# Terms of the gated long convolution laid side by side, and the skip weight folded into the first tap

## The chip, the cores and the metric

One core of a Trainium2 chip runs the whole kernel in one launch. The metric is the device time of one execution in microseconds (us), taken as the median over several runs. TensorE (PE) multiplies matrices, VectorE (DVE), ScalarE (ACT) and GpSimd (POOL) work element by element, and SyncE (SP) issues DMA transfers. Each engine runs its own instruction stream in order, and the streams meet only at semaphores.

## The reference

A decoder block in fp32 on x of 8 x 256 x 512: causal attention with 16 heads and linear position biases, then a gated long convolution (called the mixer here), then a mixture of 8 experts of which each token uses two. Only the mixer matters here:

```python
# k = v = ctx, q = layernorm(x); 32 heads of head_dim 8; L = 512 positions along the feature axis
kv = einsum('bhil,bhjl->bijhl', k_, v_)
y = causal_convolution(kv, ssm_kernel[h])        # by FFT in the reference, along l
out = y + kv * D[None, None, None, :, None]      # skip weight, one per head
out = einsum('bijhl,bhil->bjhl', out, q_)        # eight terms i for each output j
```

For each of the 32 mixer heads, each output j is the sum over i of eight terms q_i times the filtered product of channels i and j. The skip weight D adds the unfiltered product.

## The kernel before

**Layout.** Positions of the feature axis lie on the 128 partitions, in 4 chunks (EC) for 8 batch entries (B), so every mixer array has EC * B = 32 groups n in its free dimension. Since the product of channels i and j is symmetric, only DIAGS = 5 cyclic diagonals of the 8 x 8 table are computed: PAIRS = 40 columns for each n, with entry (d, i) standing for channels i and i + d. The other MIRROR = 3 diagonals are the mirror images of diagonals 1 to 3.

**Stages.** The attention stage ends near 414 us, the mixer runs over its 32 heads until 671.8 us, and router and experts follow. In the mixer, for head h with buffer r = h mod 4:

- SP, `load_strip`: a strip of 128 x 512 is loaded from `kern_pad`. Each partition reads the padded kernel row shifted by one element, which makes the strip the Toeplitz matrix of the causal filter. A ring of 4 strips, so the load for head h waits until head h - 4 has been convolved.
- DVE, `prepare(h, r)`, line 953: adds D[h] times the anti-diagonal matrix `anti` to the first 128 columns of the strip (both operands in SBUF). It runs two heads ahead (LEAD = 2), and PE waits for it through `strip_fixed`.
- POOL, `products`, line 521: `kv`, 32 x 40 products for each partition. After every second one of these it also computes `xlo` (line 529), the low part of an expert weight, which ACT has begun (line 712) and SP stores (line 388). This weight splitting goes on under the mixer.
- PE, `convolve`, line 1357: 10 fp32 matrix products with a moving operand of 320 columns, recorded as 20 MATMULs of each head, into one of two halves of PSUM. It may overwrite a half when the multiplications of head h - 2 have read it (`y_read`).
- ACT, `widen`, lines 704 and 705: copies q of the head to `qe` with four columns repeated, so that a window can run past channel 8.
- DVE, `contract`, lines 971, 975 and 978: three multiplications of PSUM by `qe` into `terms` (288, 1280 and 768 elements for each partition), then line 983, a reduction of 2048 elements to 256 that sums eight terms for every output. Row r of `terms` holds the r-th term of all eight outputs, at a pitch of SKEW = 11 elements, so the eight terms of one output lie 11 elements apart. The rearrangement in line 983 makes that the innermost step.

After the mixer, PE waits for `mixed` of all heads and transposes the result (line 1377). Before the attention stage, POOL makes `bias_tab` (line 487) and adds the output bias (line 466). DVE waits for `tab_ready` and for the last part of x before its first scores (line 833).

Of the kernel before, what the change touches and what calls it, by code (L numbers as in the profile page):

```python
# [20 lines left out]
P = 128  # L21
# [11 lines left out]
SKEW = MD + MIRROR  # L33
TERMS = MD * SKEW + MIRROR + 1
# [21 lines left out]
def decoder_block(nc, x, w_attn, b_qkv, b_o, ctx_rev, kern_pad, skip_d, w_router, w_up, w_gate,  # L56
                  w_down, out):
    ctx = ExitStack()
    with ctx:
# [62 lines left out]
        terms = at("terms", [P, EC * B, TERMS], 148)  # L122
        anti = at("anti", [P, P], 201)
        d_b = at("d_b", [P, MH], 201.5)
# [94 lines left out]

        sum_d = nc.dram_tensor("sum_rows", [B * S + P, E], F32, kind="Internal").ap()  # L220
# [24 lines left out]
        cx_in = sem("cx_in")  # L245
        strip_in = [sem(f"strip_in{r}") for r in range(NS)]
        strip_fixed, kv_ready, qe_ready = sem("strip_fixed"), sem("kv_ready"), sem("qe_ready")
        wrapped = sem("wrapped")
# [99 lines left out]
        def _(sp):  # L348

            sp.dma_start(X[:, 0:TB, :], x_t[:, 0:TB, :]).then_inc(x_in0, 16)  # L350
            for m in range(4):
# [15 lines left out]
            def load_strip(h, r, first=False):  # L367
# [74 lines left out]
        def _(pool):  # L442
# [47 lines left out]
            pool.wait_ge(small_in, 16 * 4)  # L490
            add_bo(0)

            def turn(b, par, wo=True, proj=True, hT=True):
# [4 lines left out]
                if hT:  # L498
# [11 lines left out]
            pool.memset(anti[:, :], 0.0).then_inc(consts, 1)  # L510
            pool.wait_ge(consts, 6)
# [97 lines left out]
        def _(act_e):  # L609
# [58 lines left out]
            act_e.wait_ge(small_in, 16 * 4)  # L668
# [119 lines left out]
        def _(dve):  # L788
# [103 lines left out]
            dve.wait_ge(small_in, 16 * 4)  # L892
# [10 lines left out]
            dve.wait_ge(x_in, 16)  # L903

# [46 lines left out]
            def prepare(h, r):  # L951
# [608 lines left out]
```

## Time and profile before

| what | value |
|---|---|
| median of 3 runs | 1055.39 us (1055.07 to 1057.42) |
| span of the profiled execution | 1057.0 us |
| PE busy | 899.7 us, 85% |
| DVE busy | 664.3 us, 63% |
| ACT busy | 325.0 us, 31% |
| POOL busy | 307.5 us, 29% |
| share of the chain that ended last | PE 52%, DVE 29%, issue 10%, DMA 4% |
| granted TensorE clock, mean | 0.916 |

The shares are averages over stages with different limits. PE has the largest share over the span, but the change touches the mixer, roughly from 414 to 672 us, and what it is worth has to be read there. A group of instructions is given with its busy time and the mean duration of one, and behind the bar with the idle time of the engine ahead of it and what ended that. Of a matrix product only the rate at which they follow each other tells its cost, since they are pipelined.

### The profile page before, as it was taken

To read this page: it belongs to the slowest core of one execution; us is meant where nothing else is said; L and a number is where in the kernel's file an instruction comes from. 1 tells how busy PE (TensorE), PEld (TensorE's weight loads), DVE (VectorE), ACT (ScalarE), POOL (GpSimd) and SP (SyncE) were. 2 spreads that over 40 slices of the span, in tenths; PEclk is the share of its full clock that TensorE was granted. 3 is DMA by queue.
4 is the path that set the end of the run, shared out by engine and by line. 5 is a ranking of instruction groups with operands and counts; after the bars stand their busy time and mean duration, and the time that the engine had idled before them with its cause. 6 is when DMAs were issued, how large, how long until landed. Compare 5 with 4: busy or idle time off the path is not lost.

```text
span 1057.0 us, 16794 instructions
## 1 busy us (share of the span) xinstructions
PE 899.7 (85%) x5125; PEld 691.1 (65%) x5126; DVE 664.3 (63%) x1877; ACT 325.0 (31%) x912; POOL 307.5 (29%) x347
## 2 busy tenths in 40 slices
PE   4999998999999885977887877594899999999991
PEld 3787776778777764645555545364778778778770
DVE  6676877778686774899999999978222222222220
ACT  3453645555464552111111111130122222222220
POOL 4100001011010002744455552120344444444421
PEclk9998998999898977999999999695799999999995
DMA  8000000000000321444566543497547775644336
GB/s 329 1 2 1 2 2 2 0 0 0 1 2 1 144 97 50 166 154 155 190 203 203 174 166 111 163 332 299 206 71 212 215 205 108 182 72 72 65 40 179
DMA packets 34194, 120.99 MB, mean 114 GB/s; under 512 B 4320, under 2 KB 4320, under 8 KB 33440
## 3 DMA queue, kind: packets, MB, share of 16 engines
q1 hardware_dynamic: 25408, 99.93, 26.6%
q0 software_dynamic: 8736, 20.45, 10.6%
q8 instruction: 25, 0.41, 0.2%
q14 instruction: 25, 0.20, 0.1%
HBM read 78.68 MB, written 45.88 MB: 118 GB/s over the span
## 4 chain that ended last, share of the span: by engine, by line
PE 52%; DVE 29%; issue 10%; DMA 4%; ACT 2%; POOL 1%; SPq 1%; DVEq 1%; POOLq 0%; ACTq 0%
PE ps L1195 15%; PE ps L1458 14%; DVE QX L983 11%; PE ps L1478 9%; DVE terms L975 4%; PE ps L1252 3%; PE ps L1265 3%; DVE terms L978 3%; DMA wd<-w_down 2%; PE ps L1451 2%; DVE terms L971 1%; DVE sc L852 1%; PE ps L1205 1%; PE ps L1469 1%; PE ps L1279 1%
## 5 line engine op out<-in xcount | busy, mean ns | idle before, releaser
L1357 PE MATMUL ps<-kv,strip 128*128 128x320 f32 x640 | 192.2, 459 | 48.9 <-DVE terms L978 45.9
L1357 PEld LDWEIGHTS ps<-kv,strip 128*128 128x128 f32 x640 | 126.4, 201 | 114.5 <-issue 61.6
L1458 PE MATMUL ps<-whl,xgTh 128*128 x624 | 169.0, 353 | 3.3 <-DMA whl<-split_weights 1.8
L1458 PEld LDWEIGHTS ps<-whl,xgTh 128*128 128x128 f32 x624 | 108.5, 190 | 21.8 <-issue 21.8
L983 DVE TENSOR_REDUCE QX<-terms 128x2048 f32 (+1 forms) x32 | 119.4, 3731 | 0.9
L655 ACT ACTIVATE sc<-sc,nm 128x128 f32<-128x128 f32 (+1 forms) x256 | 112.8, 445 | 22.5 <-DVE nm L840 22.2
L1478 PE MATMUL ps<-wd,guT 128*128 (+1 forms) x234 | 107.0, 593 | 0.8 <-DVE guT L1157 0.8
L1155 DVE COPY guT<-ps 128x256 f32<-128x256 f32 x39 | 16.6, 425 | 135.7 <-PE ps L1469 135.7
L1458 PE MATMUL ps<-whl,xgTl 128*128 x312 | 101.0, 324 | 0.0
L460 POOL TENSOR_TENSOR rs<-ve,mhalf 128x2 f32<-128x2 f32 x16 | 11.4, 712 | 266.2 <-DVE ve L803 266.2
L521 POOL TENSOR_TENSOR kv<-cx 128x1280 f32 (+1 forms) x32 | 74.5, 2338 | 46.2 <-PE ps L1357 46.2
L1252 PE MATMUL ps<-kT,qT 32*128 32x128 f32 (+1 forms) x512 | 70.8, 368 | 15.5 <-DVE mx L836 15.5
L1195 PE MATMUL ps<-hTh,whi 128*128 128x256 f32 x256 | 74.6, 291 | 0.0
L704 ACT ACTIVATE qe<-QX 128x256 f32 (+1 forms) x32 | 13.3, 416 | 196.8 <-DVE terms L978 196.7
L1195 PE MATMUL ps<-hTl,whi 128*128 128x256 f32 x256 | 72.7, 284 | 0.0
L1195 PE MATMUL ps<-hTh,wlo 128*128 128x256 f32 x256 | 72.5, 283 | 0.0
L529 POOL TENSOR_TENSOR xlo<-xraw,xhi 128x1408 fp32r<-128x1408 f32 x16 | 50.8, 3177 | 71.7 <-ACT xhi L712 71.7
L833 DVE CUSTOM_DVE_ANT_0 sc<-ps,bias_tab 128x128 f32<-128x128 f32 x128 | 36.6, 286 | 55.5 <-issue 55.0
L1265 PE MATMUL ps<-ident,sc 128*128 128x128 f32 x384 | 58.8, 292 | 12.2 <-DVE pT L857 12.2
L852 DVE TENSOR_SCALAR sc<-sc,rsum 128x128 f32<-128x128 f32 (+1 forms) x256 | 67.3, 326 | 2.3
L587 POOL DMA_INDIRECT sum_rows<-yo,dcol x39 | 62.0, 1590 | 16.3 <-issue 15.4
L1478 PEld LDWEIGHTS ps<-wd,guT 128*128 128x128 f32 (+1 forms) x234 | 41.5, 191 | 38.3 <-issue 38.3
(174 smaller groups left out, 1689.6 us busy)
## 6 DMA issues: line engine op xcount, KB each, us to landing
whl<-split_weights SPq DMA_DIRECT2D x32, 704.0 KB, 6.1
split_weights<-xhi SPq DMA_DIRECT2D x16, 704.0 KB, 3.2
split_weights<-xlo SPq DMA_DIRECT2D x16, 704.0 KB, 4.9
strip<-kern_pad SPq DMA_DIRECT2D x32, 256.0 KB, 4.2
cx<-ctx_rev SPq DMA_DIRECT2D x1, 6144.0 KB, 18.1
wd<-w_down SPq DMA_DIRECT2D x8, 768.0 KB, 11.1
xraw<-w_up SPq DMA_DIRECT2D x8, 704.0 KB, 4.2
xraw<-w_gate SPq DMA_DIRECT2D x8, 704.0 KB, 4.6
```

What stands on the lines that cost most here:

```text
L521: pool.tensor_tensor(kv[:, r, :, :].rearrange("p n (d i) -> p n d i", d=DIAGS), c[:, :, 0:MD].unsqueeze(2).to_broadcast([P, EC * B, DIAGS, ...
L529: pool.tensor_tensor(xlo[:, m, :], xraw[:, m, :], xhi[:, m, :].bitcast(F32), ALU.subtract).then_inc(xlo_ready[m], 1)
L587: pool.indirect_dma_start(out=sum_d[:, :], out_offset=bass.IndirectOffsetOnAxis(ap=dcol[:, r:r + 1], axis=0), in_=yo[:, r, :], in_offset=N ...
L655: ins = act_e.activation(s_t, s_t, ACT.Exp, bias=nm[:, h, t:t + 1], accum_out=sums[:, h, t:t + 1])
L852: ins = dve.tensor_scalar(p_t, p_t, rsum[:, h, t:t + 1], None, ALU.mult)
L983: dve.tensor_reduce(mixer_rows(h), terms[:, :, 0:MD * SKEW].rearrange("p n (r j) -> p n j r", r=MD)[:, :, 0:MD, :], AX.X, ALU.add).then_in ...
L1195: mm = pe.matmul(dst, lhs, rhs, start=(c == 0 and i == 0), stop=(c == n - 1 and i == 2))
L1252: mm = pe.matmul(ps[:, SB[h % 2], P * t:P + 2 * P * t], qT[par][rows, g, P * t:P * t + P], kT[par][rows, g, 0:P + P * t], start=True, stop ...
L1265: mm = pe.transpose(ps[:, PB[h % 2], P * i:P * i + P], sc[:, h % NE, P * i:P * i + P], ident[:, :])
L1357: mm = pe.matmul(convolved(r)[:, B * lo:B * lo + B, 0:PAIRS], strip[:, r, P * (lo - m):P * (lo - m) + P], kv[:, r, B * m:B * m + B, :], st ...
L1458: mm = pe.matmul(ps[:, bank_w, 0:F], rows[:, r % 2, c, :], whl[:, bass.ds(e, 1), m, part, F * c:F * c + F].squeeze(1), start=(c == 0 and i ...
L1478: mm = pe.matmul(ps[:, 4 + r % 2, :], guT[0:k, r % 2, c, :], wd[0:k, bass.ds(e, 1), c, :].squeeze(1), start=(c == 0), stop=(c == FC - 1))
```

## The change

- `terms` is laid out by output: the eight terms of output j of group n stand at 88 n + 8 j to 88 n + 8 j + 7, and the reduction reads them with an innermost step of one element. Each group has three rows more, into which the terms of mirrored pairs past channel 8 fall unused, and the first group has 24 elements (SPILL) ahead of it.
- The pairs are ordered with i outside and the diagonal d inside, in `kv` and so in PSUM. The three multiplications become: 1280 elements (for each i five diagonals, written in runs of five), then 768 elements (for each i three mirrored terms, the innermost step of the write is 9 elements), then 288 elements (the mirrored terms that wrap around, written at an innermost step of 9 too). The factor q of the last two is a broadcast along the innermost dimension. The number of elements does not change. The wait for `wrapped` between the multiplications is gone.
- D is added once to column 127 of the padded kernel rows, for all 32 heads in one instruction of 32 x 1 on POOL. The rows are loaded, changed and stored to a scratch tensor `kern_d` in device memory ahead of the attention stage, and strips are loaded from there. `prepare`, `anti` and `d_b` are gone. PE waits for the strip's DMA itself.
- New waits: SP for `kern_fixed`, ahead of the store; DVE for `kern_stored`, ahead of its first attention turn; SP for `kern_stored`, ahead of the strips. The last heads of the mixer are no longer unrolled on DVE: one loop of 8 x 4 heads.

```diff
-SKEW = MD + MIRROR
-TERMS = MD * SKEW + MIRROR + 1
+SPILL = MIRROR * MD
+TERMS = (MD + MIRROR) * MD
@@ SP
-                    sp.dma_start(d_b[:, :], skip_d.partition_broadcast(P)).then_inc(small_in, 16)
+                    sp.dma_start(kern_sb[:, :], kern_pad).then_inc(kern_in, 16)
+                    sp.dma_start(skip_c[:, :], skip_d.rearrange("(h o) -> h o", o=1)).then_inc(kern_in, 16)
                     sp.dma_start(wr[:, :, :], w_router).then_inc(small_in, 16)
             sp.dma_start(X[:, 2 * TB:TILES, :], x_t[:, 2 * TB:TILES, :]).then_inc(x_in, 16)
+            sp.wait_ge(kern_fixed, 1)
+            sp.dma_start(kern_d, kern_sb[:, :]).then_inc(kern_stored, 16)
...
-                src = kern_pad[bass.ds(h, 1), :]
+                src = kern_d[bass.ds(h, 1), :]
...
+            sp.wait_ge(kern_stored, 16)
             sp.wait_ge(x1_ready, TB * B)
@@ POOL, behind bias_tab
+            pool.wait_ge(kern_in, 32)
+            pool.tensor_tensor(kern_sb[:, P - 1:P], kern_sb[:, P - 1:P], skip_c[:, :], ALU.add).then_inc(kern_fixed, 1)
...
-            pool.memset(anti[:, :], 0.0).then_inc(consts, 1)
-            pool.affine_select(out=anti[:, :], in_=anti[:, :], compare_op=ALU.not_equal, fill=1.0,
-                               base=-(P - 1), pattern=[[1, P]], channel_multiplier=1).then_inc(consts, 1)
@@ POOL, products
-                pool.tensor_tensor(kv[:, r, :, :].rearrange("p n (d i) -> p n d i", d=DIAGS),
-                                   c[:, :, 0:MD].unsqueeze(2).to_broadcast([P, EC * B, DIAGS, MD]),
-                                   windows(c, [[MW * MH, EC * B], [1, DIAGS], [1, MD]]),
+                pool.tensor_tensor(kv[:, r, :, :].rearrange("p n (i d) -> p n i d", d=DIAGS),
+                                   c[:, :, 0:MD].unsqueeze(3).to_broadcast([P, EC * B, MD, DIAGS]),
+                                   windows(c, [[MW * MH, EC * B], [1, MD], [1, DIAGS]]),
                                    ALU.mult).then_inc(kv_ready, 1)
@@ DVE
             dve.wait_ge(x_in, 16)
+            dve.wait_ge(kern_stored, 16)
...
-            def prepare(h, r):
-                dve.wait_ge(strip_in[r], 16 if isinstance(h, int) and h < NS else 4 * (h - r) + 16)
-                dve.scalar_tensor_tensor(out=strip[:, r, 0:P], in0=anti[:, :],
-                                         scalar=d_b[:, bass.ds(h, 1)], in1=strip[:, r, 0:P],
-                                         op0=ALU.mult, op1=ALU.add).then_inc(strip_fixed, 1)
             def contract(h, r):
-                dve.tensor_tensor(grid(z, DIAGS * SKEW, SKEW, MIRROR, MIRROR),
-                                  grid(y, 2 * MD - 1, MD - 1, MIRROR, MIRROR),
-                                  windows(q, dims + [[-1, MIRROR], [1, MIRROR]], MD - 1), ALU.mult)\
-                    .then_inc(wrapped, 1)
-                dve.tensor_tensor(grid(z, 0, SKEW, DIAGS, MD), grid(y, 0, MD, DIAGS, MD),
-                                  windows(q, dims + [[1, DIAGS], [1, MD]]), ALU.mult)
-                dve.wait_ge(wrapped, h + 1)
-                dve.tensor_tensor(grid(z, DIAGS * SKEW + 1, SKEW + 1, MIRROR, MD),
-                                  grid(y, MD, MD, MIRROR, MD),
-                                  windows(q, dims + [[0, MIRROR], [1, MD]]), ALU.mult).then_inc(y_read, 1)
+                def spots(start, dims):
+                    return windows(z, [[TERMS, EC * B]] + dims, SPILL + start)
+                dve.tensor_tensor(spots(0, [[MD, MD], [1, DIAGS]]), y,
+                                  windows(q, [[MW, EC * B], [1, MD], [1, DIAGS]]), ALU.mult)
+                dve.tensor_tensor(spots(MD + DIAGS, [[MD, MD], [MD + 1, MIRROR]]), y[:, :, :, 1:1 + MIRROR],
+                                  q[:, :, 0:MD].unsqueeze(3).to_broadcast([P, EC * B, MD, MIRROR]), ALU.mult)
+                dve.tensor_tensor(spots(DIAGS - 2 * MD, [[MD, MIRROR], [MD + 1, MIRROR]]),
+                                  y[:, :, MD - MIRROR:MD, 1:1 + MIRROR],
+                                  q[:, :, MD - MIRROR:MD].unsqueeze(3).to_broadcast([P, EC * B, MIRROR, MIRROR]),
+                                  ALU.mult).then_inc(y_read, 1)
                 dve.wait_ge(y_read, h + 1)
                 carry()
-                dve.tensor_reduce(mixer_rows(h),
-                                  terms[:, :, 0:MD * SKEW].rearrange("p n (r j) -> p n j r", r=MD)[:, :, 0:MD, :],
-                                  AX.X, ALU.add).then_inc(mixed, 1)
+                dve.tensor_reduce(mixer_rows(h), spots(0, [[MD, MD], [1, MD]]), AX.X, ALU.add).then_inc(mixed, 1)
                 dve.wait_ge(mixed, h + 1)
...
-            LEAD = 2
-            for h in range(LEAD):
-                prepare(h, h)
-            with dve.Fori(0, MH // NS - 1) as i:
+            with dve.Fori(0, MH // NS) as i:
                 for r in range(NS):
-                    prepare(NS * i + r + LEAD, (r + LEAD) % NS)
                     contract(NS * i + r, r)
-            for h in range(MH - NS, MH):
-                if h + LEAD < MH:
-                    prepare(h + LEAD, (h + LEAD) % NS)
-                contract(h, h % NS)
@@ PE, convolve
-                pe.wait_ge(strip_fixed, h + 1)
+                pe.wait_ge(strip_in[r], 16 if isinstance(h, int) else 4 * (h - r) + 16)
```

## Rows read from the trace of the kernel before

**Rows 1.** Busy time of each engine in the mixer's stretch, with clock and DMA share
```profile
414.00:672.00 258.00, 194.33 (x649) 128.18 (x650) 240.12 (x201) 41.08 (x82) 126.21 (x51) 0.92 0.50 167
```

**Rows 2.** Page, costliest groups: busy, mean ns | idle time before, and what ended it
```profile
L1357 PE MATMUL ps<-kv,strip 128*128 128x320 f32 x640 | 192.2, 459 | 48.9 <-DVE terms L978 45.9
```

**Rows 3.** DVE's groups by shape, 433.8 to 668.11 us
```profile
L983 DVE TENSOR_REDUCE QX<-terms 128x2048 f32 x28 | 104.6, 3734 | 0.7
L975 DVE TENSOR_TENSOR terms<-ps,qe 128x1280 f32<-128x1280 f32 x31 | 45.8, 1477 | 0.0
L978 DVE TENSOR_TENSOR terms<-ps,qe 128x768 f32<-128x768 f32 x31 | 29.3, 944 | 0.0
L953 DVE SCALAR_TENSOR_TENSOR strip<-anti,d_b,strip 128x128 f32<-128x128 f32 x29 | 25.3, 873 | 7.2 <-DVE QX L983 5.2
...
L971 DVE TENSOR_TENSOR terms<-ps,qe 128x288 f32<-128x288 f32 x31 | 14.2, 458 | 0.1
```

**Rows 4.** Timeline of DVE: first reduction, two heads of the loop, last two reductions
```profile
433.86 3.77 DVE L983 TENSOR_REDUCE QX<-terms 128x2048 f32 x1
...
507.12 1.29 DVE L953 SCALAR_TENSOR_TENSOR strip<-anti,d_b,strip 128x128 f32<-128x128 f32 x1 [0.23 <-DVE QX L983]
508.33 0.45 DVE L971 TENSOR_TENSOR terms<-ps,qe 128x288 f32<-128x288 f32 x1
...
515.05 0.35 DVE L953 SCALAR_TENSOR_TENSOR strip<-anti,d_b,strip 128x128 f32<-128x128 f32 x1
515.32 0.47 DVE L971 TENSOR_TENSOR terms<-ps,qe 128x288 f32<-128x288 f32 x1
...
661.65 3.65 DVE L983 TENSOR_REDUCE QX<-terms 128x256 f32<-128x2048 f32 x1
...
668.10 3.65 DVE L983 TENSOR_REDUCE QX<-terms 128x256 f32<-128x2048 f32 x1
```

**Rows 5.** DVE's groups of the whole span, by shape: reductions in the router stage
```profile
L1116 DVE TENSOR_REDUCE eidf<-cmp 128x39 f32<-128x312 f32 x1 | 0.5, 477 | 0.0
...
L1056 DVE TENSOR_REDUCE cnt<-padded 128x8 f32<-128x128 f32 x1 | 0.4, 380 | 0.0
...
L1077 DVE TENSOR_REDUCE ntile<-cmp 128x8 f32<-128x128 f32 x1 | 0.3, 286 | 0.0
...
L1084 DVE TENSOR_REDUCE cumt<-cmp 128x8 f32<-128x64 f32 x1 | 0.2, 220 | 0.0
```

**Rows 6.** The same view: a product with one operand broadcast along the innermost dimension
```profile
L1100 DVE TENSOR_TENSOR hot_f<-iota_j,sdivf 128x640 f32<-128x640 f32 x2 | 1.6, 822 | 0.0
```

**Rows 7.** Timeline of PE: one head's matrix products in the loop
```profile
518.18 5.62 PE L1357 MATMUL ps<-kv,strip 128*128 128x320 f32 x20 [1.44 <-DVE terms L978]
```

**Rows 8.** Timeline of all engines, 417 to 431 us: the start of the mixer
```profile
417.43 9.43 POOL L521 TENSOR_TENSOR kv<-cx 128x1280 f32<-128x1280 f32 x4
...
420.50 6.51 DVE L953 SCALAR_TENSOR_TENSOR strip<-anti,d_b,strip 128x128 f32<-128x128 f32 x3 [2.75 <-ACT QX L616]
...
422.62 17.68 PE L1357 MATMUL ps<-kv,strip 128*128 128x320 f32 x55 [2.84 <-DVE strip L953]
430.98 0.47 DVE L971 TENSOR_TENSOR terms<-ps,qe 128x288 f32<-128x288 f32 x1 [3.97 <-PE ps L1357]
```

**Rows 9.** Groups of POOL, 400 to 640 us
```profile
L521 POOL TENSOR_TENSOR kv<-cx 128x1280 f32 (+1 forms) x32 | 74.5, 2338 | 46.2 <-PE ps L1357 46.2
L529 POOL TENSOR_TENSOR xlo<-xraw,xhi 128x1408 fp32r<-128x1408 f32 x14 | 44.5, 3175 | 52.6 <-ACT xhi L712 52.6
```

**Rows 10.** Start of the kernel, timeline
```profile
6.49 0.62 SPq L360 DMA_DIRECT2D X<-x  x1
...
9.80 3.88 POOL L487 TENSOR_SCALAR_AFFINE_SELECT bias_tab<-bias_tab 128x4096 f32<-128x4096 f32 x1 [0.89 <-DVE bias_tab L880]
...
39.25 0.28 DVE L833 CUSTOM_DVE_ANT_0 sc<-ps,bias_tab 128x128 f32<-128x128 f32 x1
```

**Rows 11.** DMA issues: KB each, median us from issue to landing
```profile
X<-x SPq DMA_DIRECT2D x1, 3072.0 KB, 20.2
```

More of the change, by code:

```diff
@@ L121, in decoder_block @@
         qe = at("qe", [P, 2, EC * B, MW], 64)
-        terms = at("terms", [P, EC * B, TERMS], 148)
-        anti = at("anti", [P, P], 201)
-        d_b = at("d_b", [P, MH], 201.5)
+        terms_at = at("terms", [P, SPILL + EC * B * TERMS], 148)
+        kern_sb = at("kern_sb", [MH, KPAD], 180)
+        skip_c = at("skip_c", [MH, 1], 201.5)
         xraw = at("xraw", [P, 2, EC * F], 160)
@@ L218, in decoder_block @@
         split_d = nc.dram_tensor("split_weights", [P, NX, 2, 2, EC * F], F32, kind="Internal").ap()
+        kern_d = nc.dram_tensor("kern_rows", [MH, KPAD], F32, kind="Internal").ap()
         sum_d = nc.dram_tensor("sum_rows", [B * S + P, E], F32, kind="Internal").ap()
@@ L245, in decoder_block @@
         cx_in = sem("cx_in")
+        kern_in, kern_fixed, kern_stored = sem("kern_in"), sem("kern_fixed"), sem("kern_stored")
         strip_in = [sem(f"strip_in{r}") for r in range(NS)]
-        strip_fixed, kv_ready, qe_ready = sem("strip_fixed"), sem("kv_ready"), sem("qe_ready")
-        wrapped = sem("wrapped")
+        kv_ready, qe_ready = sem("kv_ready"), sem("qe_ready")
         y_full, y_read, mixed = sem("y_full"), sem("y_read"), sem("mixed")
@@ L489, in _ @@
                                channel_multiplier=1).then_inc(tab_ready, 1)
-            pool.wait_ge(small_in, 16 * 4)
+            pool.wait_ge(kern_in, 32)
+            pool.tensor_tensor(kern_sb[:, P - 1:P], kern_sb[:, P - 1:P], skip_c[:, :], ALU.add).then_inc(kern_fixed, 1)
+            pool.wait_ge(small_in, 16 * 3)
             add_bo(0)
@@ L509, in _ @@
             pool.wait_ge(av_done, GROUPS * B)
-            pool.memset(anti[:, :], 0.0).then_inc(consts, 1)
-            pool.wait_ge(consts, 6)
-            pool.affine_select(out=anti[:, :], in_=anti[:, :], compare_op=ALU.not_equal, fill=1.0,
-                               base=-(P - 1), pattern=[[1, P]], channel_multiplier=1).then_inc(consts, 1)
             pool.wait_ge(cx_in, 16)
@@ L667, in _ @@
             v_out(TB, 0)
-            act_e.wait_ge(small_in, 16 * 4)
+            act_e.wait_ge(small_in, 16 * 3)
             for g in range(GROUPS):
@@ L891, in _ @@
             weights_lo(K_)
-            dve.wait_ge(small_in, 16 * 4)
+            dve.wait_ge(small_in, 16 * 3)
             q_out(2 * TB, 0, 0)
@@ L944, in _ @@
             layer_out(ln2, x_tile(B - 1), hn, mv2, rs2, B - 1)
-            def prepare(h, r):
-                dve.wait_ge(strip_in[r], 16 if isinstance(h, int) and h < NS else 4 * (h - r) + 16)
-                dve.scalar_tensor_tensor(out=strip[:, r, 0:P], in0=anti[:, :],
-                                         scalar=d_b[:, bass.ds(h, 1)], in1=strip[:, r, 0:P],
-                                         op0=ALU.mult, op1=ALU.add).then_inc(strip_fixed, 1)
             def contract(h, r):
-                y = convolved(r)
+                y = convolved(r)[:, :, 0:PAIRS].rearrange("p n (i d) -> p n i d", d=DIAGS)
@@ L959, in contract @@
                 q = qe[:, r % 2, :, :]
-                z = terms[:, :, :]
-                dims = [[MW, EC * B]]
-                def grid(a, start, pitch, rows, width):
-                    return a[:, :, start:start + rows * pitch]\
-                        .rearrange("p n (d i) -> p n d i", i=pitch)[:, :, :, 0:width]
+                z = terms_at[:, :]
+                def spots(start, dims):
+                    return windows(z, [[TERMS, EC * B]] + dims, SPILL + start)
                 dve.wait_ge(qe_ready, h + 1)
@@ L986, in contract @@
                 dve.wait_ge(mixed, h + 1)
-            dve.wait_ge(consts, 7)
             dve.wait_ge(qx_ready, TILES)
-            LEAD = 2
-            for h in range(LEAD):
-                prepare(h, h)
-            with dve.Fori(0, MH // NS - 1) as i:
+            with dve.Fori(0, MH // NS) as i:
                 for r in range(NS):
-                    prepare(NS * i + r + LEAD, (r + LEAD) % NS)
                     contract(NS * i + r, r)
-            for h in range(MH - NS, MH):
-                if h + LEAD < MH:
-                    prepare(h + LEAD, (h + LEAD) % NS)
-                contract(h, h % NS)
```

## The prediction, made before the changed kernel ran

> **What bounds the kernel now.** I read the windows of the mixer's stretch first, since all that the change touches per head lies there. From 414 to 672 us DVE is busy 240 of 258 us, PE 194, POOL 126, ACT 41 [rows 1]: DVE sets the pace. The page says the same from PE's side: its idle time ahead of the mixer's products, 48.9 us, is ended by DVE's last multiplication (line 978), that is, by a half of PSUM that has been read [rows 2]. Next come DVE's groups by shape, for what a head costs: reduction 3.73 us, multiplications 1.48, 0.94 and 0.46, `prepare` 0.87 on average [rows 3]. Last the timeline, which shows them end to end. From the first reduction's start at 433.86 to the last one's at 668.10 are 31 heads in 234.24 us, 7.56 us a head [rows 4]. A head whose products are ready takes PE 5.62 us [rows 7]. So up to 1.9 us a head can be won on DVE before PE is the limit.
>
> **The price of the stride.** The reduction takes 3.73 us for 2048 elements, 1.82 ns each, and the multiplications (1477 - 944) / 512 = 1.04 ns each [rows 3]. The router's small reductions tell whether this is the operation or its stride. Three read their input element by element (steps of one): 64, 128 and 312 elements in 220, 286 and 477 ns, a slope of (477 - 220) / 248 = 1.04 ns. Line 1056 has the shape of line 1077, 128 elements to 8, but reads at a step of 8 elements: 380 ns against 286, so 94 ns / 128 = 0.73 ns for each hop [rows 5]. The mixer's reduction steps by 11. Side by side it would be 220 + 1984 x 1.04 = 2.28 us, so 1.45 us less; its own surcharge is 1.45 us / 2048 = 0.71 ns an element, which the 0.73 confirms. I trust this term.
>
> **The change, part by part.**
>
> 1. Reduction: 32 x 1.45 = 46.5 us less, all on the path, since DVE is the pace maker.
>
> 2. `prepare` gone. 29 of 32 stand between the first and the last reduction, 25.3 us busy [rows 3]. Each overlaps what follows by 0.08 us (507.12 + 1.29 against 508.33, 515.05 + 0.35 against 515.32 [rows 4]), so 25.3 - 29 x 0.08 = 23.0 us less. Why it takes 0.35 or 1.3 us: it has two operands in SBUF and waits for a POOL instruction under way. The first three took 6.51 us to 427.01, and POOL's first four products ended at 417.43 + 9.43 = 426.86 [rows 8]. The multiplications read only `qe` from SBUF and keep their duration whatever POOL does, before and after.
>
> 3. The start. PE's first product waited for the first `prepare` until 422.62, although the last part of QX was there when DVE was released at 420.50; POOL's first product, a fourth of 9.43 us, was done at 419.8 [rows 8]. PE starts some 2.1 us earlier, and so do DVE's first multiplications at 430.98. Gain 2.1 us.
>
> 4. The multiplications. The first (1280) writes runs of five, and y is read without a gap. Short runs cost little: line 971 has runs of three on all operands and takes 458 ns, where the slope gives 944 - 480 x 1.04 = 445 [rows 3]. Taken as nothing. Broadcasting q along the innermost step is free as well: line 1100 does that with 640 elements in 822 ns, on the line of the others (944 - 128 x 1.04 = 811) [rows 6]. But the other two, 768 + 288 = 1056 elements a head, now write at an innermost step of 9. No row of before shows a DVE write that hops. Bounds: nothing (the write side may absorb it), and twice the price of a hop in a read. I take the price of one read hop, 0.71 ns, since that is the nearest row: same engine, type and kind of pattern. 1056 x 0.71 = 0.75 us a head, 24.0 us more in all (0 to 48).
>
> 5. Gaps. After each reduction DVE waits for it (0.23 us in [rows 4]). What follows is now two waits instead of one ahead of the next instruction, which `prepare` had covered; nothing to 0.14 us a head, so up to 4 us. I take nothing and keep the 4 us in the range. The `wrapped` wait saves nothing: its multiplications ran without idle time between [rows 3].
>
> 6. POOL's products get other steps, and POOL still has room: four heads cost it 4 x 2.34 + 2 x 3.18 = 15.7 us [rows 9], against 24 us that four heads would now take. The expert weights' splitting goes round once per four heads through ACT, POOL, SP's stores and loads; SP's ordered queue holds the strip load of a head back until a store of `xlo` has landed. POOL's idle time of 46.2 us ahead of products, ended by PE, says that it waits for the mixer and not the reverse [rows 9]. Nothing.
>
> 7. Before attention. POOL's addition comes after `bias_tab` at 9.80 + 3.88 = 13.68 us; SP's store then queues behind the x load, issued at 6.49 and landing some 20.2 us later, near 27 [rows 10, 11]. DVE passes the new wait ahead of its first score at 39.25, so about 10 us of cover remain. Nothing. If the store landed after that, each us late would cost one. SP gets one issue more ahead of the weights (0.62 us for the one in [rows 10]), covered by the same margin.
>
> The sum of what the mixer saves: 46.5 + 23.0 + 2.1 - 24.0 = 47.6 us. Seen as a period: 7.56 - 0.74 - 1.45 + 0.75 = 6.12 us a head, above the 5.62 us of PE, so DVE stays the limit by 0.5 us. PE's product of a head may start when head h - 2 is read and then has two periods less the multiplications (12.2 - 3.6 = 8.6 us) to be done: the double buffer holds. The profiled execution spans 1057.0 us, 1.6 us above the median of the runs, 1055.4. From the median: 1055.4 - 47.6 = 1007.8 us.
>
> **A rule against the change.** [Rows 5] show 0.73 ns for a hop in a read and nothing for a write. The Trainium skill, page "Vector Engine (DVE) Microarchitecture Reference", section 5.2 (Measured stream behaviour on trn2), says that a port keeps its full rate only over runs of two or more adjacent words, that a write that hops far costs 1.71 ns a column instead of 1.05, and that a write stepping by 24 words costs 2.50. For reads the trace agrees in kind. An estimate from this page for a write at the step of 9 is 0.7 to 1.5 us a head; at the upper end the kernel would come out near 1033 us.
>
> **The rivals.**
>
> A. Hopping writes are cheap and PE becomes the limit. DVE would need 7.56 - 0.74 - 1.45 = 5.37 us a head, and PE's 5.62 takes over. 31 x (7.56 - 5.62) + 2.1 + 1.45 = 63.7 us less: 992 us. For: no row shows a write that hops; a hop at 0.24 ns or less would already reach PE's limit ((5.62 - 5.37) / 1.056). Against: reads of the same memory pay 0.71.
>
> B. A hopping write costs twice a hop in a read (1.42 ns), 1.5 us a head. 47.6 - 24.0 = 23.6 us less: 1032 us. For: a small step may return to the same stretch of memory too soon, and the page's 2.50 points there. Against: the rows at steps 8 and 11 show reads at 0.71 to 0.73 alike.
>
> C. Slower: a hopping write costs more than the change gives. The place is the second and third multiplication, whose end also frees PSUM for PE. The gains come to 46.5 + 23.0 + 2.1 = 71.6 us; a write loses that at 71.6 / 32 = 2.24 us a head, 2.1 ns a hop, three times the price of a read. At four times (2.84 ns, 96 us) the result is 1080 us. For: this price was never seen here. Against: each hop would have to stall for almost three times the 1.04 ns of an element.
>
> D. The change doesn't do what it says: the reduction stays at 3.73 us, since a large reduction is slow by itself. Only 71.6 - 46.5 - 24.0 = 1.1 us would be left: 1054 us, no change. Against it: rows 5 at equal shape.
>
> **How the numbers follow.** My forecast (a hop in a write at 0.4 to 1.1 ns, 995 to 1022 us) 0.55; A 0.20; B 0.17; C 0.04; D 0.04. The likeliest is 1007.8, call it 1008. Range: A at 992 and B with the 4 us of gaps at 1036 are its ends, and what lies beyond them is some 0.1 to 0.15: 991 to 1035. A difference under 0.2%, 2 us, can't be told from no change here. Faster 0.93 (forecast, A, B and a small part of D), same 0.03, slower 0.04.
>
> **What would show each step.** Line 983's successor at 2.28 us (3.73 would be D). No DVE instruction that adds `anti`, and POOL overlapping DVE freely. The 768 group at 0.94 us (A), 1.49 (forecast), 2.03 (B), over 2.5 (C), the 288 group 0.46, 0.66, 0.87; the 1280 group still at 1.48. The distance of reductions 6.1 us; if it is 5.6, PE runs without idle time ahead of its products, and DVE waits for it (A). The first multiplication near 428.9. The first score still at 39.25; later, and the store to `kern_d` is on the path. The prediction is wrong if the multiplications slow down for a reason not listed (the runs of five, the order in which y is read in PSUM), or if POOL's products grow past 4 us each with the new steps and set the pace.

## The result, and the profile after

The changed kernel takes 1014.42 us (median of 4 runs, 1013.98 to 1016.25) against 1055.77 us of the kernel before, taken beside it: a ratio of 0.961, with a 95% interval of 0.9595 to 0.9622, or 41.4 us less. Forecast were 1008 us, with a range of 991 to 1035. The profiled execution spans 1012.2 us. The time lies where it was looked for, in the mixer, but 6 us of it did not come.

DVE's groups by shape in the mixer of the changed kernel, which answer to [rows 3]:

```profile
L977 DVE TENSOR_REDUCE QX<-terms 128x2048 f32 x32 | 73.1, 2286 | 0.8
L969 DVE TENSOR_TENSOR terms<-ps,qe 128x768 f32<-128x768 f32 x31 | 47.7, 1538 | 0.0
L967 DVE TENSOR_TENSOR terms<-ps,qe 128x1280 f32<-128x1280 f32 x31 | 47.2, 1521 | 8.0 <-DVE QX L977 8.0
L971 DVE TENSOR_TENSOR terms<-ps,qe 128x288 f32<-128x288 f32 x32 | 21.5, 671 | 0.0
```

The reduction takes 2.29 us instead of 3.73, the group of 768 takes 1.54 instead of 0.94, that of 288 takes 0.67 instead of 0.46, and no instruction works on the strip. The idle time behind the reductions, 8.0 us over the heads, now stands ahead of the first multiplication. The timeline of DVE gives the distance between heads, first and last reduction (as in [rows 4]), with the first multiplication of one head of the loop:

```profile
433.48 2.29 DVE L977 TENSOR_REDUCE QX<-terms 128x2048 f32 x1
...
510.16 1.52 DVE L967 TENSOR_TENSOR terms<-ps,qe 128x1280 f32<-128x1280 f32 x1 [0.19 <-DVE QX L977]
...
624.78 2.29 DVE L977 TENSOR_REDUCE QX<-terms 128x2048 f32 x1
```

That is (624.78 - 433.48) / 31 = 6.17 us a head, against 7.56 before and 6.12 in the forecast. PE and POOL, from the page of the changed kernel and the groups of 400 to 620 us:

```profile
L1340 PE MATMUL ps<-kv,strip 128*128 128x320 f32 x640 | 180.8, 439 | 15.7 <-DVE terms L971 15.0
...
L524 POOL TENSOR_TENSOR kv<-cx 128x1280 f32 (+1 forms) x32 | 74.3, 2333 | 23.2 <-PE ps L1340 22.7 <-ACT QX L619 0.6
```

PE still waits for DVE, 15.0 us instead of the 45.9 of [rows 2], so DVE is still the limit, as forecast. POOL's products take 2.33 us as in [rows 9]: their new steps cost nothing.

Half of what did not come is at the start of the mixer. First the kernel before, timeline of DVE and POOL from the last addition of attention, then the changed kernel, with PE's first product of the mixer:

```profile
413.45 0.69 DVE L874 TENSOR_TENSOR X<-ps,X 128x512 f32<-128x512 f32 x1 [2.40 <-PE ps L1195]
...
416.67 0.20 POOL L510 MEMSET anti<- 128x128 f32 x1
416.76 1.00 DVE L808 TENSOR_SCALAR hn<-X,mv,rs 128x512 f32<-128x512 f32 x2 [0.80 <-POOL rs L460]
417.02 0.43 POOL L512 TENSOR_SCALAR_AFFINE_SELECT anti<-anti 128x128 f32<-128x128 f32 x1
```

```profile
411.37 0.69 DVE L877 TENSOR_TENSOR X<-ps,X 128x512 f32<-128x512 f32 x1 [2.43 <-PE ps L1178]
...
414.61 7.24 POOL L524 TENSOR_TENSOR kv<-cx 128x1280 f32<-128x1280 f32 x3
414.68 4.99 DVE L811 TENSOR_SCALAR hn<-X,mv,rs 128x512 f32<-128x512 f32 x2 [0.80 <-POOL rs L465]
...
422.42 28.88 PE L1340 MATMUL ps<-kv,strip 128*128 128x320 f32 x100 [0.73 <-issue]
...
429.85 1.52 DVE L967 TENSOR_TENSOR terms<-ps,qe 128x1280 f32<-128x1280 f32 x1 [10.18 <-PE ps L1340]
```

With `anti` gone, POOL's first product starts as DVE writes the last layer norm output. DVE's two instructions take 4.99 us instead of 1.00, some 2.5 us each, about the length of one POOL product (7.24 us for three). PE's first product follows the last addition by 11.05 us (411.37 to 422.42), where it was 9.17 us before (413.45 to 422.62 [rows 8]). From the last addition to the first multiplication it was 17.53 us (413.45 to 430.98), and it is 18.48 us (411.37 to 429.85). Forecast was 2.1 us less, so 3.0 us are missing here. The first multiplication comes 0.9 us later and not 1.9, because PE needs 7.43 us from its first product to it instead of 8.36. PE's granted clock is 0.50 (its lower level, 1.2 GHz) when these products start in both kernels, and it is back at 1.00 from about 426 us in the changed kernel, but only from about 428 us in the kernel before. Attention itself ends 2.1 us earlier in this one execution, and the runs of one kernel differ by as much, so nothing is concluded from that.

### The profile page after: what moved, and what is told of

It reads as the page before. It is cut to its first block, busy times and chain, and to the rows that moved or that the text cites. A ratio compares the mean times of both kernels' runs of the same rounds, so it can differ in the third digit from the quotient of the medians.

```text
span 1012.2 us, 16736 instructions
## 1 busy us (share of the span) xinstructions
PE 886.8 (88%) x5125; PEld 683.9 (68%) x5126; DVE 617.1 (61%) x1845; ACT 325.0 (32%) x912; POOL 306.3 (30%) x346
## 4 chain that ended last, share of the span: by engine, by line
PE 56%; DVE 30%; issue 8%; ACT 2%; POOL 1%; DMA 1%; DVEq 1%; POOLq 0%; ACTq 0%
PE ps L1178 15%; PE ps L1441 15%; PE ps L1461 10%; DVE QX L977 7%; DVE terms L967 5%; DVE terms L969 5%; PE ps L1235 4%; PE ps L1248 3%; PE ps L1434 2%; DVE terms L971 2%; DVE sc L855 2%; PE ps L1188 1%; PE ps L1452 1%; PE ps L1262 1%; ACT sc L658 1%
## 5 line engine op out<-in xcount | busy, mean ns | idle before, releaser
L1340 PE MATMUL ps<-kv,strip 128*128 128x320 f32 x640 | 180.8, 439 | 15.7 <-DVE terms L971 15.0
L1340 PEld LDWEIGHTS ps<-kv,strip 128*128 128x128 f32 x640 | 120.4, 192 | 76.1 <-issue 24.8
L977 DVE TENSOR_REDUCE QX<-terms 128x2048 f32 x32 | 73.1, 2286 | 0.8
L1248 PEld LDWEIGHTS ps<-ident,sc 128*128 128x128 f32 x384 | 43.2, 146 | 31.7 <-issue 11.9
```

What stands on the lines that cost most here:

```text
L977: dve.tensor_reduce(mixer_rows(h), spots(0, [[MD, MD], [1, MD]]), AX.X, ALU.add).then_inc(mixed, 1)
L1248: mm = pe.transpose(ps[:, PB[h % 2], P * i:P * i + P], sc[:, h % NE, P * i:P * i + P], ident[:, :])
L1340: mm = pe.matmul(convolved(r)[:, B * lo:B * lo + B, 0:PAIRS], strip[:, r, P * (lo - m):P * (lo - m) + P], kv[:, r, B * m:B * m + B, :], st ...
```

## The experiments

All times are ratios to the kernel before, run beside them on the same chip. A ratio of 0.001 is 1.06 us. The changed kernel stands at 0.961.

**The layout alone.** The kernel before with the new pair order, multiplications and reduction. `prepare`, `anti` and `d_b` stay. The loop keeps its lines, and only what `contract` and `products` do is new:

```diff
                     prepare(NS * i + r + LEAD, (r + LEAD) % NS)
                     contract(NS * i + r, r)      # contract, products as in the change
```

> The kernel before with the new layout alone: pair order, the three multiplications, the packed reduction; prepare, anti and d_b stay. Theory (terms add on VectorE, which sets the pace): a head is 1.45 us shorter by the reduction and 0.85 us longer by the multiplications as the changed kernel shows them (1.54 for 0.94, 0.67 for 0.46, 1.52 for 1.48), so 7.56 becomes 6.96 us and the kernel 19 us shorter, about 1036.5 us. Rival (the hopping writes only cost so much because nothing else stands beside them, or the reduction's gain needs prepare gone): within 5 us of before.

Measured: 1.0005 (0.9990 to 1.0021). No gain at all, where 19 us were expected. Its groups by shape tell where they went:

```profile
L978 DVE TENSOR_REDUCE QX<-terms 128x2048 f32 x28 | 64.0, 2286 | 0.7
...
L952 DVE SCALAR_TENSOR_TENSOR strip<-anti,d_b,strip 128x128 f32<-128x128 f32 x29 | 48.2, 1663 | 7.2 <-DVE QX L978 5.2
```

The reduction has its gain. `prepare` has grown from 25.3 us in [rows 3] to 48.2 us, 22.9 us more. It is the same instruction on the same data. Timeline, DVE and POOL:

```profile
495.59 3.16 POOL L528 TENSOR_TENSOR xlo<-xraw,xhi 128x1408 fp32r<-128x1408 f32 x1 [5.61 <-ACT xhi L711]
496.08 2.82 DVE L952 SCALAR_TENSOR_TENSOR strip<-anti,d_b,strip 128x128 f32<-128x128 f32 x1
498.82 1.50 DVE L968 TENSOR_TENSOR terms<-ps,qe 128x1280 f32<-128x1280 f32 x1
```

`prepare` starts 0.5 us after POOL's instruction and ends just behind it (at 498.90 and 498.75). Before, it came later in POOL's instruction. This is the one under the first `prepare` of [rows 4], which ends at 508.41:

```profile
505.09 3.17 POOL L529 TENSOR_TENSOR xlo<-xraw,xhi 128x1408 fp32r<-128x1408 f32 x1 [0.27 <-ACT xhi L712]
```

In both kernels POOL's `xlo` starts 2.1 us after DVE's last multiplication of the head, since ACT begins its input only then. So `prepare` ends 5.4 us after that multiplication in both, and what the reduction saves ahead of that point DVE spends waiting. This is so in two heads of four, those with a low part. In the other two `prepare` ends 1.1 to 1.4 us earlier. But in all four the multiplications take longer: from the start of the first one to the start of the reduction it is 3.58 us against 2.85. Together that leaves the reductions 7.58 us apart, against 7.56.

**The fold alone.** The changed kernel with the old pair order, multiplications and reduction:

```diff
             with dve.Fori(0, MH // NS) as i:
                 for r in range(NS):
                     contract(NS * i + r, r)      # contract, products as before; no prepare
```

> The changed kernel with the old layout: the skip weight is folded into the first tap, prepare is gone, terms, pair order and reduction are those of before. Theory: 0.74 us a head less, 23 us, with about 1 us lost at the mixer's start where GpSimd now begins before the last layer norm is out: 1034 us, a head at 6.8 us. With the layout alone the two should add up to the whole change, 41 us. Rival (prepare's time was partly cover for register reads and waits that now stand bare): 1040 us or more, a head at 7.0 us or more.

Measured: 0.9802 (0.9775 to 0.9828), 20.9 us less. The reductions are (643.42 - 430.53) / 31 = 6.87 us apart:

```profile
411.13 4.98 DVE L812 TENSOR_SCALAR hn<-X,mv,rs 128x512 f32<-128x512 f32 x2 [0.81 <-POOL rs L466]
...
430.53 3.76 DVE L982 TENSOR_REDUCE QX<-terms 128x2048 f32 x1
...
643.42 3.66 DVE L982 TENSOR_REDUCE QX<-terms 128x2048 f32 x1
```

The fold is worth nearly what the forecast put on it (0.69 us a head against 0.74), and it already has the slow layer norm output, 4.98 us. But the parts don't add up: 0 and 21 give 41 together. On top of the fold the layout brings its 20 us, and on top of the kernel before it brings nothing.

**The layout alone, with POOL in step.** Is it POOL that takes the layout's gain, or something else in that kernel? POOL is held so that it works under the multiplications and the reduction:

```diff
                     pool.wait_ge(y_full, h - KV + 1)
+                    pool.wait_ge(strip_fixed, h - 1)
...
                     products(KV * i + r, r, True)
-                    if r % 2 == 0:
+                    if r % 2 == 1:
                         low_parts(i - 1, r // 2)
```

> The kernel before with the new layout alone, and GpSimd kept in step with prepare: its product for head h + 3 waits until prepare of head h + 1 is done, and the low parts follow the odd products instead of the even ones, so that GpSimd works under the multiplications and the reduction. Theory (the layout's gain went into prepare, which waits until the GpSimd instruction under way ends): prepare takes 0.35 us in nearly all heads instead of 1.66, a head 6.4 to 6.5 us instead of 7.6, and the kernel 1020 to 1024 us. Rival (the layout's gain is lost elsewhere, in TensorE's or SyncE's part): prepare is short, but the kernel stays within 5 us of 1056.

Measured: 0.9717 (0.9685 to 0.9749), 30 us less, with POOL waiting more than in the run with the layout alone. Groups by shape and timeline of DVE and POOL:

```profile
L953 DVE SCALAR_TENSOR_TENSOR strip<-anti,d_b,strip 128x128 f32<-128x128 f32 x29 | 12.1, 416 | 13.9 <-DMA strip<-kern_pad 8.6 <-DVE QX L979 5.2
```

```profile
486.29 0.35 DVE L953 SCALAR_TENSOR_TENSOR strip<-anti,d_b,strip 128x128 f32<-128x128 f32 x1 [0.23 <-DMA strip<-kern_pad]
486.89 2.32 POOL L521 TENSOR_TENSOR kv<-cx 128x1280 f32 x1 [4.12 <-DVE strip L953]
```

`prepare` is at 0.42 us on average, and a head at 6.64 us. It is 0.2 us longer than expected, and the idle time ahead of `prepare` that ends with the strip's DMA, 8.6 us, is most of that. The likely reason, which no run isolates, is that the low parts come a head later and the strip loads stand behind their stores in SP's ordered queue. The kernel at 1025.9 us ended 2 us above the range that was expected. The cause is shown: with the collision gone, the layout brings its gain without the fold. Not all of the 30 us are the layout's, since `prepare` is also shorter than before (0.42 us against 0.87). A kernel before with POOL in step but the old layout was not run, but the timelines split the 0.92 us of a head. The reduction gives 1.44 us and the multiplications take 0.75, which leaves 0.69 us a head or 21 us for the layout. What lies between the reduction and the next multiplication, `prepare` with its waits, is 0.76 us instead of 0.98, some 7 us in all.

**POOL waits for the layer norm.** The changed kernel and one wait:

```diff
             pool.wait_ge(av_done, GROUPS * B)
+            pool.wait_ge(ln2["out"], TB * B)
             pool.wait_ge(cx_in, 16)
```

> The changed kernel, and GpSimd waits for the last layer norm output before its first mixer product. Theory: the second half of that output was held 4 us behind GpSimd's products (VectorE's two instructions took 4.99 us together instead of 1.00), and the transposes, QX and TensorE's first mixer product all came 4 us late, so the kernel gets 4 us shorter, 1010.4 us, and the two instructions take 1.0 us again. Rival (TensorE's low clock at the start sets the first head): the output comes earlier but the first multiplication doesn't, 1014 us as before.

Measured: 0.9579 (0.9552 to 0.9605), 3.2 us less than the change, where 4 were expected. The intervals overlap (0.9595 to 0.9622 for the change), so the trace has to decide:

```profile
411.25 0.69 DVE L878 TENSOR_TENSOR X<-ps,X 128x512 f32<-128x512 f32 x1 [2.41 <-PE ps L1179]
...
414.56 1.00 DVE L812 TENSOR_SCALAR hn<-X,mv,rs 128x512 f32<-128x512 f32 x2 [0.80 <-POOL rs L465]
...
418.32 21.87 PE L1341 MATMUL ps<-kv,strip 128*128 128x320 f32 x73 [0.73 <-ACT QX L620]
...
426.03 1.52 DVE L968 TENSOR_TENSOR terms<-ps,qe 128x1280 f32<-128x1280 f32 x1 [10.47 <-PE ps L1341]
```

The output takes 1.00 us again, and from the last addition to the first multiplication it is 14.78 us, 3.7 less than 18.48 and 2.75 less than the 17.53 of before. PE's first product shows it without the clock in it: 7.07 us after the last addition (411.25 to 418.32), against 11.05 in the changed kernel and 9.17 before. So the gain of 2.1 us that the forecast saw at the start was there, under a loss of 4.0 us that it did not see. The same three distances, within 0.01 us, stand in every other trace of their kind: 9.17 in the two kernels with the layout alone, 11.05 with the fold alone, without hops and with the steps tried one by one (below), 7.07 in the four later kernels that have this wait.

**Writes without a hop.** Both mirrored multiplications write runs of three, so that the sums take wrong terms. Sizes are kept:

```diff
-                dve.tensor_tensor(spots(MD + DIAGS, [[MD, MD], [MD + 1, MIRROR]]), y[:, :, :, 1:1 + MIRROR],
+                dve.tensor_tensor(spots(DIAGS, [[MD, MD], [1, MIRROR]]), y[:, :, :, 1:1 + MIRROR],
...
-                dve.tensor_tensor(spots(DIAGS - 2 * MD, [[MD, MIRROR], [MD + 1, MIRROR]]),
+                dve.tensor_tensor(spots(MD * MD, [[MD, MIRROR], [1, MIRROR]]),
```

> The changed kernel, but both mirrored multiplications write runs of three adjacent elements (over the slots behind each row's five, and into the spill rows), so the sums take wrong mirrored terms; every instruction keeps its size. Theory: the 768 and 288 groups fall to 0.96 and 0.47 us, VectorE would need 5.37 us a head, and TensorE with 5.6 to 5.7 us becomes the limit: 16 us less, 998 us, with VectorE waiting for TensorE. Rival (TensorE's products can be packed closer when it never waits, or the surcharge isn't the hop): 25 us less, 989 us, or no change at all with the groups still at 1.54 and 0.67.

Measured: 0.9380 (0.9353 to 0.9407), 24 us less than the change. Groups by shape, and the timeline of PE:

```profile
L969 DVE TENSOR_TENSOR terms<-ps,qe 128x768 f32<-128x768 f32 x32 | 30.2, 943 | 0.0
...
L971 DVE TENSOR_TENSOR terms<-ps,qe 128x288 f32<-128x288 f32 x32 | 14.3, 446 | 0.0
```

```profile
421.87 174.21 PE L1340 MATMUL ps<-kv,strip 128*128 128x320 f32 x640 [0.73 <-issue]
```

The surcharge is the hop: (1538 - 943 + 671 - 446) / 1056 = 0.78 ns for each hopping write. PE then runs all 32 heads without a pause in 174.21 us, 5.44 us a head and not 5.62. The 5.62 of [rows 7] is one head from its first start to its last end, and the tail of a matrix product lies under the next head where there is one. The 5.44 still has in it the first head, which began at a granted clock of 0.50 (1.2 GHz). PE did not become the limit as expected: DVE waits for it in the first five heads only, and then the reductions are 5.36 us apart three times and 5.66 once in four heads, 5.43 on average. The first part of the rival in the expectation was right: the gain is 24 us and not 16.

**What a hop costs, step by step.** The changed kernel with 23 more multiplications ahead of attention:

```diff
+            dve.tensor_tensor(windows(probe_o[:, :], [[1, 8], [9, 96]]), windows(ps[:, 6, :], [[96, 8], [1, 96]]),
+                              windows(ident[:, :], [[0, 8], [0, 96]]), ALU.mult).then_inc(probed, 1)
+            dve.wait_ge(probed, 8)
```

> The changed kernel with 23 more VectorE multiplications of 768 (one 736 or so where a step doesn't divide) elements ahead of the attention stage, while GpSimd is idle: PSUM times SBUF into SBUF, written at steps of 1, 2, 3, 4, 5, 8, 9, 11, 16, 24 and 32 elements, then PSUM read at steps of 2, 4, 5, 9, 16 and 24, then SBUF read at steps of 2, 4, 8, 9, 11 and 24. They only add time, about 30 us. Theory (a hop costs the same at any step above the adjacent element, 0.7 to 0.77 ns, in SBUF reads and writes): 0.94 us at step 1 and 1.48 to 1.54 at all others. Rival by the rule that a write stepping by 24 words costs 2.50 ns an element: 2.0 us at step 24, and something between at 9. For PSUM reads no theory: between 0.94 and 1.54.

All had 768 elements. Timeline of DVE, in the order writes at steps 1, 2, 3, 4, 9, 24, 32, then PSUM read at steps 5 and 24, then SBUF read at steps 2, 9 and 24:

```profile
40.79 0.96 DVE L911 TENSOR_TENSOR probe_o<-ps,ident 128x768 f32<-128x768 f32 x1
41.78 0.96 DVE L913 TENSOR_TENSOR probe_o<-ps,ident 128x768 f32<-128x768 f32 x1
42.78 1.17 DVE L915 TENSOR_TENSOR probe_o<-ps,ident 128x768 f32<-128x768 f32 x1
43.98 1.50 DVE L917 TENSOR_TENSOR probe_o<-ps,ident 128x768 f32<-128x768 f32 x1
...
48.63 1.52 DVE L923 TENSOR_TENSOR probe_o<-ps,ident 128x768 f32<-128x768 f32 x1
...
53.18 2.07 DVE L929 TENSOR_TENSOR probe_o<-ps,ident 128x768 f32<-128x768 f32 x1
55.29 1.44 DVE L931 TENSOR_TENSOR probe_o<-ps,ident 128x768 f32<-128x768 f32 x1
...
58.75 0.96 DVE L937 TENSOR_TENSOR probe_o<-ps,ident 128x768 f32<-128x768 f32 x1
...
61.72 0.96 DVE L943 TENSOR_TENSOR probe_o<-ps,ident 128x768 f32<-128x768 f32 x1
62.71 0.96 DVE L945 TENSOR_TENSOR probe_o<-ps,bias_tab 128x768 f32<-128x768 f32 x1
...
66.80 1.51 DVE L951 TENSOR_TENSOR probe_o<-ps,bias_tab 128x768 f32<-128x768 f32 x1
...
69.88 2.05 DVE L955 TENSOR_TENSOR probe_o<-ps,bias_tab 128x768 f32<-128x768 f32 x1
```

SBUF costs the same for reads and writes wherever both were tried: nothing at steps 1 and 2, 0.27 ns an element at 3 (a write only), 0.63 to 0.74 from 4 on, except at 24, where it is (2.07 - 0.96) / 768 = 1.45 ns. So the theory held at the steps that the kernel uses but not at 2, 3 and 24, and the rival held at 24 and nowhere between. A PSUM read costs nothing at the steps tried: 2, 4, 5, 9, 16 and 24. Each was measured once, in one execution.

**Two buffers of terms, then the loads moved.** Added to the POOL wait, first:

```diff
-                z = terms_at[:, :]
+                z = terms_at[r % 2][:, :]
+                if not (isinstance(h, int) and h < 2):
+                    dve.wait_ge(mixed, h - 1)
...
                 dve.tensor_reduce(mixer_rows(h), spots(0, [[MD, MD], [1, MD]]), AX.X, ALU.add).then_inc(mixed, 1)
-                dve.wait_ge(mixed, h + 1)
```

> The changed kernel with GpSimd waiting for the last layer norm output, and two buffers of terms in turn, so that VectorE waits for the sum of head h - 2 and no longer for the one just issued. Theory (VectorE sets the pace, and the idle time behind each reduction, three times 0.19 and once 0.5 us in four heads, is that wait with its register reads behind it): 0.26 us a head less, 5.9 us a head, 8 us less than the kernel with the wait alone, 1004 us; TensorE's 5.44 us isn't reached. Rival (the idle time is the register reads and the loop's branch, wait or not): 1012 us, idle time unchanged.

Measured: 0.9462 (0.9437 to 0.9488), 12 us less than with the POOL wait alone, where 8 were expected. The idle time behind the reductions is gone, and they are (612.53 - 432.23) / 31 = 5.82 us apart in its timeline. Even the overlap of 0.08 us between instructions is back, which the expectation had left out:

```profile
478.53 2.29 DVE L980 TENSOR_REDUCE QX<-terms 128x2048 f32 x1
480.74 1.52 DVE L970 TENSOR_TENSOR terms<-ps,qe 128x1280 f32<-128x1280 f32 x1
```

Second, the loads of the kernel rows and of D are issued behind the last weight:

```diff
                 if m == 0:
...
-                    sp.dma_start(kern_sb[:, :], kern_pad).then_inc(kern_in, 16)
-                    sp.dma_start(skip_c[:, :], skip_d.rearrange("(h o) -> h o", o=1)).then_inc(kern_in, 16)
...
+            sp.dma_start(kern_sb[:, :], kern_pad).then_inc(kern_in, 16)
+            sp.dma_start(skip_c[:, :], skip_d.rearrange("(h o) -> h o", o=1)).then_inc(kern_in, 16)
             sp.dma_start(X[:, 2 * TB:TILES, :], x_t[:, 2 * TB:TILES, :]).then_inc(x_in, 16)
```

> The one before, and the two loads of the kernel rows and of D are issued behind the last weight instead of ahead of the second, with GpSimd's addition behind its first output bias. Theory: the two issues held the later weights and x back, which moved the first score from 39.25 to 39.7 us; it comes back to 39.3 us and the kernel gets 0.5 us shorter, 1003.5 us. Rival (the store to the scratch rows is on the path): the first score comes later, by as much as the loads do, 4 us and more, 1008 us.

Measured: 0.9452 (0.9430 to 0.9474), not to be told from the one before. DVE's first score came at 39.42 in that one and at 38.65 in this one. It did not come later, so nothing waits for the store. Whether the moved loads brought anything stays open: the three kernels without these loads have their first score at 39.25, 39.55 and 38.70 us, which differ by as much.

**Hops moved into the PSUM reads.** The probe names a place where a hop is free. The mirrored terms are taken by output instead of by input: y is read at a step of minus four, and the results are written in runs of three. Two small multiplications cover the first three outputs, where mirrored terms wrap around, and the junk that they leave is overwritten. Of its edit, the new multiplications:

```diff
+                dve.tensor_tensor(spots(DIAGS, [[MD + 1, MIRROR], [1, MIRROR]]),
+                                  columns(r, MD * DIAGS - MIRROR - 1, [[1, MIRROR], [-(DIAGS - 1), MIRROR]]),
+                                  windows(q, [[MW, EC * B], [0, MIRROR], [-1, MIRROR]], MD - 1), ALU.mult)\
+                    .then_inc(wrapped, 1)
+                dve.tensor_tensor(spots(MD + DIAGS, [[MD, 2], [MD + 1, 2]]), columns(r, 1, [[DIAGS, 2], [1, 2]]),
+                                  windows(q, [[MW, EC * B], [1, 2], [0, 2]]), ALU.mult).then_inc(wrapped, 1)
...
+                dve.tensor_tensor(spots(MIRROR * MD + DIAGS, [[MD, DIAGS], [1, MIRROR]]),
+                                  columns(r, MIRROR * DIAGS - (DIAGS - 1), [[DIAGS, DIAGS], [-(DIAGS - 1), MIRROR]]),
+                                  windows(q, [[MW, EC * B], [1, DIAGS], [-1, MIRROR]], MIRROR - 1), ALU.mult)\
+                    .then_inc(y_read, 1)
```

> The kernel with the GpSimd wait, two buffers of terms and the late load, and the mirrored terms ordered by output: VectorE reads them from PSUM at a step of minus four elements and writes them in runs of three; three small multiplications of 288, 128 and 480 elements take the place of 768 and 288, and only the one of 128 writes at a hop. Theory (a hop in a PSUM read is free, as the probe shows; VectorE would need about 5.0 us a head, so TensorE's 5.44 us is the limit): 0.4 us a head less, 12 us less than the late load kernel's 999, 987 us, and TensorE's products run without idle time from the first head to the last. Rival (reads of PSUM that step backwards in small groups cost what hopping writes cost): 999 us or more, the group of 480 at 1.0 us instead of 0.6.

Measured: 0.9316 (0.9297 to 0.9335), 984.6 us, 72 us less than before and 2 us below what was expected. Timeline of DVE, one head, and of PE:

```profile
486.66 2.29 DVE L991 TENSOR_REDUCE QX<-terms 128x2048 f32 x1
489.26 0.48 DVE L975 TENSOR_TENSOR terms<-ps,qe 128x288 f32<-128x288 f32 x1 [0.32 <-PE ps L1355]
489.64 0.32 DVE L979 TENSOR_TENSOR terms<-ps,qe 128x128 f32<-128x128 f32 x1
489.84 1.51 DVE L982 TENSOR_TENSOR terms<-ps,qe 128x1280 f32<-128x1280 f32 x1
491.25 0.64 DVE L985 TENSOR_TENSOR terms<-ps,qe 128x480 f32<-128x480 f32 x1
```

```profile
417.29 174.15 PE L1355 MATMUL ps<-kv,strip 128*128 128x320 f32 x640 [0.73 <-ACT QX L621]
```

The group of 480 reads PSUM with hops and takes 0.64 us, the price of a packed one. DVE waits for PE in every head, by some 0.3 us, and PE doesn't stop: the mixer has changed its limit. The reductions are now 5.38 us apart, (594.32 - 427.36) / 31 = 5.39 on average, and that is what a head costs PE at the full granted clock.

**The same with one buffer of terms.**

> The one before with one buffer of terms, so that VectorE waits for each sum again. Theory (TensorE is the limit with 0.4 us a head to spare on VectorE, and the wait costs 0.26): the same time within 2 us, 987 us. Rival (the wait stands in the chain from one head to the next whatever the limit): 8 us more, 995 us.

Measured: 0.9330 (0.9310 to 0.9349), 984.8 us, the same, as expected. A wait that was worth 0.3 us a head while DVE was the limit is worth nothing once PE is.

## Why the prediction was right, and where it was off

- **What bounds the kernel.** Right: DVE set the pace before and after, 6.17 us a head against the 6.12 of the forecast. PE's limit was put at 5.62 us and is 5.38. The forecast did not rest on it, but rival A did. The kernel without hops is what rival A describes: there DVE keeps the pace at 5.43 us a head, 6 us less in all than A had it, and the start is 3 us worse, so the 990.9 us measured lie near A's 992. [Rows 7] also show only the common head: in the kernel before, one head of four took PE up to 7.31 us, behind an idle time of 2.43 us, at a lower granted clock (0.51 from 503 to 505 us, under the one that took 7.26). That cost nothing while DVE set the pace. In the changed kernel, where PE's idle times are at most 0.8 us, no head of the loop takes longer than 5.65 us.
- **Reduction (1).** 2.28 us predicted, 2.286 measured. Two rows of 0.3 and 0.4 us in another stage were enough to price it, since they had the same shape and differed in the step alone.
- **`prepare` (2).** Its reading (two operands in SBUF, held by POOL) was right, and its size, 23.0 us, nearly so for this change: the fold alone brings (7.56 - 6.87) x 31 = 21 us. What the sum does not say is that (1) depends on (2). The layout alone brings nothing, because `prepare` grows by 22.9 us. The total came out since the change does both, and the prediction did not ask what would have happened otherwise.
- **The start (3).** This step failed. It said 2.1 us less, and 0.95 us more was measured. It followed only the instructions that went away on DVE, and not what POOL does 0.7 us earlier without `anti`: it holds the last layer norm output for 4 us. The run with the POOL wait shows both halves at PE's first product: it is 2.10 us earlier than before (9.17 - 7.07), as forecast, and the collision takes 3.98 us (11.05 - 7.07). At the first multiplication the two are 2.75 and 3.7 us, since PE's granted clock rises at another point of the first head in each kernel. The Trainium skill, "SBUF — State Buffer", section "SBUF: two separate sides", calls the port pair of VectorE and GpSimd an exclusive lock that one instruction holds to its end. The 4.99 us above agree with it, and so do the rows of `prepare`.
- **The multiplications (4).** A hop in a write at 0.71 ns was predicted, and 0.76 ns was measured ((1538 - 944 + 671 - 458) / 1056). The 1280 group, taken as free, costs 0.04 us more. By the durations that is 0.1 us a head, but the instructions overlap a little. From the start of the first to the start of the reduction a head takes 3.63 us against 2.85, so 0.78 us more for the forecast's 0.75, or 1 us in all. Rivals B and C are out, and D is out by (1). The rule that stood against the change, from the Trainium skill's "Vector Engine (DVE) Microarchitecture Reference", section 5.2, holds at its own step of 24: 1.04 + 1.45 = 2.49 ns here against the 2.50 stated. It doesn't reach the step of 9, which stands at 1.77. That only runs of two or more adjacent words keep the full rate, as the prediction cites it from there, is not borne out at a step of 2, where no two words are adjacent: 0.96 us for 768 elements, written or read.
- **Gaps (5).** 0.19 us three times and 0.5 once in four heads, 8.0 us in all against 7.2 before. The allowance of up to 4 us was not needed.
- **Before attention (7).** The new wait was covered, as predicted. The first score came at 39.73 us instead of 39.25. The traces of kernels without the new loads lie between 38.70 and 39.55, so this settles nothing about SP's extra issues.

So of the 47.6 us of the sum, 3.0 are missing at the start and nearly 2 in the heads, some 0.05 us in each. The rest, about 1 us, is within the spread of the runs.

## What to carry to other kernels

An instruction that can be held by another engine for as long as that engine's instruction lasts is no fixed term of a sum: time saved ahead of it may all go into its wait, and its price has to be read from where it falls in the other engine's work, and from what releases that work: here it started a fixed 2.1 us behind DVE's own multiplications. Ask the same of what is removed from the other engine, which then starts earlier onto something new. And a stride has a place: if a hop must be paid, read it where it is free, which here was PSUM. A wait is worth what the limit makes it: the one behind each reduction cost 12 us while DVE set the pace, and nothing once PE did.

## What the runs showed of the hardware that was not expected

- VectorE reads PSUM at steps of 2, 4, 5, 9, 16 and 24 elements at the full rate (0.96 us for 768 elements), and SBUF at a step of 2 as well. From a step of 4 on, SBUF costs 1.44 to 1.53 us, reading or writing, and 2.05 to 2.07 at 24.
- VectorE's subtract and multiply with its operand and output in SBUF was held by POOL's products (4.99 us for two instructions instead of 1.00), although it has only one large operand. The multiplications of PSUM by SBUF and the reduction never were (2.28 to 2.29 us for each reduction of the changed kernel).
- Making POOL wait more brought 30 us (1.0005 with the layout alone, 0.9717 with the layout and POOL in step).
- TensorE's 20 MATMULs of a head follow in 5.38 us when it never waits (hops moved into the PSUM reads), and show as 5.62 us when a head stands alone.
